# A three-layer vision kernel: a written order of pieces for each engine instead of turns

## What was changed

The turns are replaced by three strings, one for each of TensorE, ScalarE and VectorE. Each letter takes the next piece of a part: f front, s search, d dense, b back, r rows, x setup; all pairs of a part are one long generator. Pieces that held two waits are cut in two, empty pieces are dropped, GpSimd's program stays. So that pieces may come in any such order, some waits are new (free_bank, bank_read, turned, biased), and three tiles move: the turned probabilities take the place of qk, the turned sums that of q_exp, and sums_sb has its own tile. The sums of the last two chunks and their turning move from back to rows.

```diff
-PACE = (2, 3, 2, 2, 2, 0, 2, 2)
-EVEN = (0,) + (1,) * 12 + (0, 0, 1, 1, 1)
-ROWS_AT = (5, 8, 11, 14, 18)
+PE_ORDER = (
+    "xffxffffffffffffffffffffbffsffffffrsffrfdddfrffdfffdrddfffdfrdddrfdfrdddrdddrffffrdsfffrfddfddddfrff"
...
+DVE_ORDER = (
+    "fffxfxffffxfffffffffffffsssfssssfsssffssfsrssfssssssssssssdffddfddfdddfddfffffddfffddssfdsddrfsdssff"
+    "sdssddsffddssdsssdssdffddffddfddfffffrfffssfsdbbfsddbsbsffddssbsddsfbfddssddssbdsdssdrffbbbfbfbbdfdf"
+    "ffffddbbfdbdbbddddbbdbbddbffddrfdddsfsffsffsdssddsbbssddbsbfddfsddsfssbsddssfrbddfdfffbddbbbbbbfddfd"
...
-        def in_turns(*parts):
-
-            parts = list(parts)
-            while parts:
-                parts = [part for part in parts if next(part, "over") != "over"]
...
+        def in_order(order, **parts):
+
+            for letter in order:
+                assert next(parts[letter], "over") != "over", letter
+            for letter, part in parts.items():
+                assert next(part, "over") == "over", letter
...
-            def rows(p, at=ROWS_AT):
-                turn = 0
-                for c, first in enumerate(at):
-                    for _ in range(first - turn):
-                        yield
-                    take(p, c, (0,))
+            def rows(p):
+                for n in range(2):
+                    for c in range(4) if n == 0 else range(4, CHUNKS):
+                        for half in range(2):
+                            take(p, c, (half,))
+                            yield
+                    turn_sums(p, n)
                     yield
...
+            def free_bank():
+
+                if picked[0] > 0:
+                    eng.wait_ge(s_search, picked[0] + 2)
...
-            for i in range(1, pairs - 2):
-                in_turns(front(i + 2), dense(i), paced(search(i + 1, room=BB[2]), EVEN), back(i - 1), rows(i))
-            in_turns(search(pairs - 1), back(pairs - 3), rows(pairs - 2), dense(pairs - 2))
-            in_turns(back(pairs - 2), rows(pairs - 1), dense(pairs - 1))
-            in_turns(back(pairs - 1))
...
+            in_order(PE_ORDER, f=pairs_of(front), s=pairs_of(search, (0, 1)), d=pairs_of(dense), b=pairs_of(back),
+                     r=pairs_of(rows), x=setup())
...
-            def rows(p, at=ROWS_AT):
-                yield
-
+            def rows(p):
                 for n in range(2):
                     eng.wait_ge(s_search, p + 2 if p > 0 else n + 1)
                     eng.wait_ge(s_gu, CHUNKS + 2 * CHUNKS * p + n * CHUNKS)
...
-                    if n == 0:
-                        for _ in range(at[CHUNKS // 2 - 1] + 1):
-                            yield
+                    yield
...
+            in_order(DVE_ORDER, f=pairs_of(front), s=pairs_of(search, (0, 1)), d=pairs_of(dense), b=pairs_of(back),
+                     r=pairs_of(rows), x=setup())
```

More of the change, by code:

```diff
@@ new lines @@
+ACT_ORDER = (
+    "ffxffffffffffffffffffffbsffffffffssffdddfdddfddfffffddfdfffdfdddffddsddffddrrdffsdfffdfddfddfddfffff"
+    "drfffffrdddbfdbbfdbbbsddfbfddddfbsdbdbdfffffbbbfbdfrdrffbfffbddfdbdffffbbddbdddbddddbbrdddffrdfdfddf"
+    "fdffsdbbbffddbddbbsddfbddfdbffbddbbbbfbfrddbbfddfrdbdffffbddbddbdbddddbbrddrffdfdfdbdsdbbfddffffdfbs"
+    "dbdbffbffbddfffbddbbbbfbfrfffrbbdbdddbddbddbdddbddddbbrdddffrdfdfddffdffsdbbbffddbddbsddbfddfbdddbff"
+    "bddbbbbfbfrddbbfddfrdbdffffbddbddbdddbddrrdddbbdbdbbddffsdbbffbdffsddbfffdfbffbddbbbbbfddbrfbfffrfdb"
+    "dffffbddbddbdddbdddddbbddrrdddddbbdbdsddbbdbddsddbdddbddbddbbbbbddddbbdddbdddbrddrbdbdbdddbddddbdddd"
+    "ddddddddddrrddbbbddbbddbbddbbddbbbbbddbbdbdbbbbbbrrrrbbbbbbbbbbbbbbbbbbbbbb"
+)
@@ L183, in vit_tower_kernel @@
         prob_a = sb("prob_a", [P, 1024])
-        probT_a = sb("probT_a", [P, 1024])
+        probT_a = qk
         y_a = prob_a
-        yT_a = qk
+        yT_a = q_exp
         z_a = q_exp
@@ L444, in window_pair, with pairs_of @@
             return xw[:, gw * 512 + q * P:gw * 512 + (q + 1) * P]
-        def in_turns(*parts):
-            parts = list(parts)
-            while parts:
-                parts = [part for part in parts if next(part, "over") != "over"]
[L452 to L456, removed]
-                yield
+        def in_order(order, **parts):
[3 more added lines that the diff above has]
+                assert next(part, "over") == "over", letter
+        def pairs_of(part, first=()):
+            for p in range(pairs):
+                for made in ([part(p)] if p > 0 or not first else [part(0, n) for n in first]):
+                    yield from made
         def nth(p, part):
@@ L538, in front @@
                        .then_inc(s_qk, 1)
+                if turned[0] > 0:
+                    eng.wait_ge(s_dc, turned[0])
                 for gw in range(GW):
@@ L573, in front @@
                 for gw in range(GW):
+                    if gw == 4:
+                        yield
                     if gw % 4 == 0:
@@ L582, in front @@
                 for n in range(2):
+                    if n == 1:
+                        yield
                     eng.wait_ge(s_ytc, 2 * p + n + 1)
@@ L636, in front, with search @@
                         ins.then_inc(s_sim, 1)
-            def search(p, part=None, room=FB[1]):
-                for _ in range(TURN_AT):
-                    yield
+                yield
+            def search(p, part=None):
+                room = FB[3] if part is not None else BB[2]
                 eng.wait_ge(s_fw, nth(p, part))
+                if part is None and bank_read[0]:
+                    eng.wait_ge(*bank_read[0])
                 eng.nop(nofuse=True)
@@ L651, in search @@
                 ins.then_inc(s_ft, 1)
+                if part is None:
+                    picked[0] = p
+                yield
             def take(p, c, halves=(0, 1)):
@@ L715, in back @@
                 ins.then_inc(s_vt, 1)
+                bank_read[0] = s_e2, 2 * p + 2
                 yield
                 for h in range(NH):
+                    if h == 4:
+                        yield
                     eng.wait_ge(s_p2, 2 * p + h // 4 + 1)
+                    if h == 4:
+                        free_bank()
                     ins = eng.transpose(BB[1 + h // 4][:, h % 4 * P:(h % 4 + 1) * P], s2[:, h * P:(h + 1) * P],
@@ L742, in back @@
                 eng.nop(nofuse=True)
+                free_bank()
                 eng.transpose(BB[2][0:C, 0:P], xn_b[:, :], ident[:, :]).then_inc(s_xbt, 1)
+                bank_read[0] = s_xbtc, 2 * p + 1
                 yield
                 eng.wait_ge(s_xbtc, 2 * p + 1)
+                free_bank()
                 for m in range(2):
@@ L758, in back @@
                     m, half = n // 2, n % 2
+                    if n == 2:
+                        free_bank()
                     if n == 3:
+                        bank_read[0] = s_e3, 4 * p + 3
+                        yield
                         eng.wait_ge(s_e3, 4 * p + 1)
@@ L808, in back @@
                 ins.then_inc(s_ff2, 1)
+                yield
             def dense(p):
                 first = isinstance(p, int) and p == 0
-                for k in range(PIECES + 3):
+                for k in range(2, PIECES + 3):
                     if k >= 3:
@@ L825, in dense @@
                     if 2 <= k < PIECES + 2:
+                        if k >= 3:
+                            yield
                         eng.wait_ge(s_dw, PIECES * p + k - 1)
+                        if biased[0] > 0:
+                            eng.wait_ge(s_qkbc, biased[0])
                         eng.nop(nofuse=True)
@@ L838, in _, with setup @@
             eng.nop().then_inc(s_gu, CHUNKS)
-            def second():
-                for _ in range(7):
-                    yield
+            def setup():
                 eng.wait_ge(s_cs, 16)
[L845 to L850, removed]
-            for i in range(1, pairs - 2):
-                in_turns(front(i + 2), dense(i), paced(search(i + 1, room=BB[2]), EVEN), back(i - 1), rows(i))
-            in_turns(search(pairs - 1), back(pairs - 3), rows(pairs - 2), dense(pairs - 2))
-            in_turns(back(pairs - 2), rows(pairs - 1), dense(pairs - 1))
-            in_turns(back(pairs - 1))
+                yield
+                eng.wait_ge(s_cb, 16)
+                yield
+            in_order(PE_ORDER, f=pairs_of(front), s=pairs_of(search, (0, 1)), d=pairs_of(dense), b=pairs_of(back),
+                     r=pairs_of(rows), x=setup())
         @block.scalar
@@ L927, in front @@
                     copy(sims[:, n * 512:(n + 1) * 512], FB[1 - n][:, :], s_simc)
+                yield
             def search(p, part=None):
-                for _ in range(EXP_AT):
-                    yield
                 eng.wait_ge(s_fm, nth(p, part))
@@ L934, in search @@
                 eng.activation(fexp[:, hs, :], fin[:, hs, :], ACT.Exp).then_inc(s_fe, 1)
+                yield
                 if part == 0:
                     return
```

(87 more changed lines are left out.)

75 lines of the change are left out of this document (46 added, 29 removed).

## The computation

```python
h = L0_tok(x)                                   # windows of 8x8 pixels pooled into tokens by attention
h = h + L0_attn(layernorm(h))                   # attention with a relative bias
# product-key memory: the best 16 of 64 keys in two halves, then the best 16 of their sums
scores, idx = top_k(sim, 16)
final_scores, pk = top_k(scores[0][..., :, None] + scores[1][..., None, :], 16)
k = einsum('bnhk,bnhkd->bnhd', softmax(final_scores), keys_table[ind])
v = einsum('bnhk,bnhkd->bnhd', softmax(final_scores), values_table[ind])
h = h + causal_attention(q, k, v) @ Wo
h = h + L1_attn(layernorm(h))                   # differential attention, 16 heads of 16
h = h + L1_ffn(layernorm(h))                    # GELU network on the top half of tokens by a router
```

## The kernel as it stood

| | before |
|---|---|
| median of 3 runs | 1237.24 us (1233.76 to 1237.67) |
| profiled execution | 1233.29 us, span 1231.4 us |
| TensorE busy | 747.3 us, 61% of the span |
| VectorE busy | 817.4 us, 66% |
| ScalarE busy | 447.5 us, 36% |
| GpSimd busy | 786.1 us, 64% |
| chain that ended last | VectorE 44%, TensorE 26%, GpSimd 15%, issue 9%, ScalarE 4% |

### Profiler output for the unedited kernel

How to read it: one execution, slowest core, us unless ns; L and a number is a source line. 1 busy time by engine, 2 the same in 40 slices (tenths; PEclk the granted TensorE clock), 3 DMA queues, 4 the chain that set the end, 5 groups by cost and what they waited for, 6 DMA issues and landing times.

```text
span 1231.4 us, 18486 instructions
## 1 busy us (share of the span) xinstructions
PE 747.3 (61%) x6088; PEld 577.4 (47%) x6088; DVE 817.4 (66%) x3169; ACT 447.5 (36%) x1316; POOL 786.1 (64%) x781
## 2 busy tenths in 40 slices
PE   3414463677657666667579566866575764865263
PEld 2313242565446545556357445654464552654142
DVE  3378569658788787768776887787879770543024
ACT  1201112454534443344434452445243531632042
POOL 0007777574557777677777777777777777777600
PEclk9655656797878797788867787877786785877555
DMA  8301544111411151115111521111111111211100
GB/s 324 137 1 50 188 120 149 66 50 40 162 33 51 51 188 48 47 48 186 49 49 52 183 56 46 47 51 52 47 52 52 50 51 52 53 50 51 47 0 1
DMA packets 31790, 93.23 MB, mean 76 GB/s; under 512 B 13904, under 2 KB 13904, under 8 KB 28368
## 3 DMA queue, kind: packets, MB, share of 16 engines
q0 software_dynamic: 24576, 50.38, 15.0%
q1 hardware_dynamic: 4496, 35.65, 7.4%
q10 hardware_dynamic: 2624, 6.04, 1.4%
HBM read 91.76 MB, written 0.26 MB: 75 GB/s over the span
## 4 chain that ended last, share of the span: by engine, by line
DVE 44%; PE 26%; POOL 15%; issue 9%; ACT 4%; DMA 1%; DVEq 0%; ACTq 0%; POOLq 0%; SPq 0%
POOL gath L509 15%; DVE dense_s L1341 3%; PE front L821 3%; DVE dense_s L1334 3%; DVE fidx L1241 2%; DVE sims L1240 2%; PE back L710 2%; DVE topi_u L1310 2%; PE sums L666 2%; DVE sims L1238 2%; DVE topi_u L1302 2%; PE front L584 2%; DVE sims_b L1303 2%; DVE qsum L1112 2%; PE front L551 2%
## 5 line engine op out<-in xcount | busy, mean ns | idle before, releaser
L509 POOL DMA_INDIRECT gath<-in_table,idx_live x768 | 783.0, 1020 | 270.8 <-issue 225.0
L821 PE MATMUL front<-dense_t,table_live 128*128 128x128 f32 x1024 | 180.2, 332 | 34.4 <-ACT dense_t L860 34.1
L821 PEld LDWEIGHTS front<-dense_t,table_live 128*128 128x128 f32 x1024 | 160.5, 237 | 61.9 <-ACT dense_t L860 36.4
L1052 ACT ACTIVATE dense_e<-dense_s,bias 128x512 f32<-128x512 f32 x128 | 92.4, 722 | 133.1 <-DVE dense_s L1341 132.9
L666 PE MATMUL sums<-gath,w_live 128*32 128x128 f32 x1536 | 74.9, 330 | 62.6 <-DMA gath<-in_table,idx_live 56.7
L1334 DVE SCALAR_TENSOR_TENSOR dense_s<-dense_s,dense_e 128x512 f32<-128x512 f32 x128 | 87.1, 680 | 18.4 <-ACT dense_e L1052 17.8
L860 ACT ACTIVATE dense_t<-front 128x512 f32<-128x512 f32 x128 | 75.6, 590 | 62.5 <-PE front L829 61.8
L829 PE MATMUL front<-packed,dense_s 128*128 128x128 f32 x512 | 93.8, 315 | 0.0
L1341 DVE SCALAR_TENSOR_TENSOR dense_s<-dist 128x512 f32<-128x512 f32 x128 | 87.7, 685 | 4.8 <-PE front L829 4.6
L666 PEld LDWEIGHTS sums<-gath,w_live 128*32 128x32 f32 x1536 | 44.8, 128 | 80.0 <-DMA gath<-in_table,idx_live 53.6
L829 PEld LDWEIGHTS front<-packed,dense_s 128*128 128x128 f32 x512 | 74.9, 167 | 1.1 <-issue 1.1
(11 more groups left out here) (302 smaller groups left out, 1685.8 us busy)
## 6 DMA issues: line engine op xcount, KB each, us to landing
xw<-in_xw SPq DMA_DIRECT2D x16, 1024.0 KB, 6.7
xT<-in_xT SPq DMA_DIRECT2D x8, 2048.0 KB
gath<-in_table,idx_live POOLq DMA_INDIRECT x768
packed<-in_packed ACTq DMA_DIRECT2D x1, 1665.5 KB, 20.5
packed<-in_packed ACTq DMA_DIRECT2D x1, 1434.5 KB, 12.0
packed<-in_packed ACTq DMA_DIRECT2D x1, 490.0 KB, 6.5
out_h<-out_sb ACTq DMA_DIRECT2D x8, 32.0 KB, 1.5
table_live<-in_table SPq DMA_DIRECT2D x1, 0.5 KB, 26.9
```

The lines of the kernel that those rows point to most:

```text
L509: eng.indirect_dma_start(gath[:, slot(c, k), :], None, a["table"], bass.IndirectOffsetOnAxis(idx_live[:, side, t:t + 1], axis=0))\
L821: ins = eng.matmul(FB[3][:, h * P:(h + 1) * P], table_live[:, h, j + m, :], dense_t[:, m * P:(m + 1) * P], start=(j + m == 0), stop=(j + m ...
L1052: eng.activation(dense_e[:, :], dense_s[:, k % 3, :], ACT.Exp, bias=bias_of[p % 2][:, k // 8:k // 8 + 1])\
```

## Timing with the edit

Faster: a run takes 4.3% less time than it did.

The changed kernel takes 1184.29 us (1182.17 to 1186.64, four runs), beside 1236.63 us for the kernel before (1233.76 to 1237.67, four runs): the ratio is 0.957, 95% interval 0.953 to 0.960. Its profiled execution took 1186.64 us, with a span of 1184.8 us.

What follows compares the result with a forecast made beforehand. GpSimd's stream of row gathers was taken to bound the kernel. Savings of 42 us in steady pairs, some 22 us where pairs 1 and 2 start and about 3 us at the end gave 1237 - 67 = 1170 us, range 1130 to 1220.

Steps and rivals of the forecast that it cites:

- this bound: Whole kernel: the stream of row gathers on GpSimd, 93.1 to 1164.0 us, 1071 us for 768 gathers.
- this direction: Whole kernel: faster, chance 0.8, against same at 0.06 and slower at 0.14.
- the floor of the gathers: Whole kernel: 768 gathers at 1.25 us want 960 us; 93 + 960 + 67 gives at least 1120 us.
- the 111 us above that for losses: Gather stream: 111 us lost beyond 960 us, only 36.7 us of it named as waits for TensorE, the rest spread.
- 42 us from six steady pairs: Steady pairs: about 124 us each instead of 131, 7 us over six pairs, 42 us saved.
- 22 us where pairs 1 and 2 start: Starts of pairs 1 and 2: some 22 us won back.
- The first gather: Start of the stream: stays near 93 us, as search still follows front(0).
- The end: End of the kernel: about 3 us saved, as pieces are finer there.
- The sum of 67: Whole kernel: total predicted saving of 67 us, taken from 1237 to give 1170 us.
- 83% of it at a shorter period: Steady pair: 120 us a pair needs VectorE 83% busy, possible, but not with its present waits.
- the half of a pair: Search on VectorE: done between the two weight spreads of the pair before, so indices come half a pair early.
- The way to the other side: Fixed order blocks on its head piece, VectorE and TensorE waits feed each other: pair 138 us, about 1280 us; slower 0.14.

## Review

### Why the prediction was right in its time and wrong in its terms

**The cause of the outcome.** The kernel is 52 us faster (1236.6 to 1184.3 us) because the written order no longer lets GpSimd's gathers starve. Their stream, from the first gather's start to the last's, fell from 1070.9 to 1019.0 us; in it the waits for ring slots fell from 36.7 to 0.6 us and those for indices from 16.2 to none, 52.3 us together. It is the order: the new code with the old order took 1238.8 us, the time of before. The prediction had named this bound and this direction, and its range of 1130 to 1220 us around 1170 holds the result.

**Two latenesses, one behind the other.** Before, pair 1's gathers filled the ring at 293 us and stood until TensorE freed slots by its takes (a take multiplies half a chunk of gathered rows); and the indices of pair 2 came only at 390.5 us. Putting the takes of pair 1 early removed the named waits and changed nothing (1239.2 us), as GpSimd then stood 37.3 us for the indices. Early indices without early takes were not run; in the kernel before GpSimd waited only 0.58 us for those of pair 2, so little was to be had there by them alone. With both search and takes early in every stage of the old turns, the kernel took 1211.8 us, about half of the gain. The rest is a stream that is another 17 us shorter (1019.0, 1036.3) and an end 14.5 us shorter (65.8, 80.3), less 6.7 us of a later first gather; which pieces of the written order bring these was not taken apart.

**The step that failed: the floor of the gathers.** The prediction took 1.25 us a gather from 16 starts in 20 us, so 960 us for 768 and, with 93 us ahead and 67 behind, a floor of 1120 us. It held the 111 us above that for losses, of which it could name 36.7 us as waits. The trace of the kernel before splits them otherwise: 52.9 us are waits (36.7 for ring slots, 16.2 for indices), and 58.0 us are gathers that last longer than their median of 944 ns (783.0 us in sum for 768). The first kind a new order could take, and it took nearly all. The second, which the prediction put at nothing, stayed, 55.0 us of 780.0:

```profile
L509 POOL DMA_INDIRECT gath<-in_table,idx_live x768 | 783.0, 1020 | 270.8 <-issue 225.0
L528 POOL DMA_INDIRECT gath<-in_table,idx_live x768 | 780.0, 1016 | 238.6 <-issue 228.5
```

The two lines are of the kernel before and after (busy, mean ns | idle before). So with GpSimd hardly waiting for anybody the stream still takes 1019 us, 1.33 us a gather, and the forecast floor of 1120 us is out of reach of any order that leaves the mean gather at 1016 ns: with 100 us ahead and 66 us behind the stream, 1185 is already all of it. The 20 us from which the rate was read were a stretch in which few gathers are lengthened (15.43 us busy for 16, 964 ns each); in 120 us the changed kernel starts 91 to 93.

**So the terms were misplaced, and their errors cancelled in part.** The prediction wanted 42 us from six steady pairs, 131 us each down to 124. They gave 9.4 us (773.0 before, 763.6 after). Only pairs 2 to 4 had repeated every 131 us (391.0 to 784.9 us); they came down to 127 (355.4 to 737.0) and gave 12.2 us. Pairs 5 to 7 already took 126 us each before, and lost 2.9. It wanted 22 us where pairs 1 and 2 start, and there lay 42.5. The first gather came 6.9 us later, which the prediction had set at zero: 3.9 us are front pieces of pair 1 that VectorE now puts into the first search, and the other 3.0 us lie ahead of that search, which began as late with the old order in the new code (70.1 us, for 67.1 before). The end gave 1.6 us of 3. The sum of 67 fell to 46.6 us of span; that the time still came within 14 us of the forecast is partly luck.

**What held.** VectorE is busy for 98.06 of 122 us in a steady pair, 80%, where the prediction asked 83% of it at a shorter period. The indices come early: those of pair 2 lie ready for 51 us before they are used and those of the other pairs for 16 to 42, though not for the half of a pair, some 63 us, that it said. The way to the other side, a fixed order that blocks on its head, was real as a mechanism: with search early in the old turns, one misplaced set of takes cost 35 us (1246.8 against 1211.8 us). In the written order of the change GpSimd waited 0.6 us for TensorE and nothing for indices, so it did not show there.

**Why a gather costs 1.33 us.** It takes 944 ns in the median and some 300 ns pass between two, but it takes 1016 ns in the mean, because some are lengthened while VectorE runs operations that read two SBUF tensors. With the dense operations replaced by reductions that read one, VectorE as busy as before, the mean fell to 976 ns and the kernel to 1165.3 us. Those reductions also write less, but it is the reading: in the changed kernel eight gathers start under operations that read at most one SBUF tensor and write 512 or 1024 elements a partition, and none is over 3 ns longer than the median. The Trainium skill (SBUF — State Buffer, Who interferes with whom) says that a VectorE instruction with two SBUF inputs contends with a GpSimd instruction that reads SBUF, since its second input comes through an interface that both share. The run with one input agrees: 30.7 us less gather time.

How much longer a gather gets can be read in the timeline of the changed kernel (start, length, what), GpSimd first:

```profile
615.09 0.94 POOL L528 DMA_INDIRECT gath<-in_table,idx_live  x1 [0.30 <-issue]
616.33 1.09 POOL L528 DMA_INDIRECT gath<-in_table,idx_live  x1 [0.30 <-issue]
617.73 0.94 POOL L528 DMA_INDIRECT gath<-in_table,idx_live  x1 [0.31 <-issue]
618.98 1.13 POOL L528 DMA_INDIRECT gath<-in_table,idx_live  x1 [0.30 <-issue]
620.41 1.18 POOL L528 DMA_INDIRECT gath<-in_table,idx_live  x1 [0.30 <-issue]
```

```profile
615.92 0.68 DVE L1416 SCALAR_TENSOR_TENSOR dense_s<-dense_s,dense_e 128x512 f32<-128x512 f32 x1
616.52 0.69 DVE L1425 SCALAR_TENSOR_TENSOR dense_s<-dist 128x512 f32<-128x512 f32 x1
618.00 0.69 DVE L1416 SCALAR_TENSOR_TENSOR dense_s<-dense_s,dense_e 128x512 f32<-128x512 f32 x1 [0.79 <-ACT dense_e L1130]
618.60 0.68 DVE L1425 SCALAR_TENSOR_TENSOR dense_s<-dist 128x512 f32<-128x512 f32 x1
620.08 0.69 DVE L1416 SCALAR_TENSOR_TENSOR dense_s<-dense_s,dense_e 128x512 f32<-128x512 f32 x1 [0.79 <-ACT dense_e L1130]
```

The gathers of 616.33, 618.98 and 620.41 start while such an operation runs, with 0.27, 0.30 and 0.36 us of it left, and are 0.15, 0.19 and 0.24 us long beyond the median: each time 0.11 to 0.12 us less than was left. That of 617.73 meets one only from 618.00 on and is not lengthened. So a gather waits out what is left of the operation some 0.12 us after its own start. The whole trace of the changed kernel bears this out: 201 gathers start at least 0.07 us into an operation with two SBUF inputs that still has 0.13 us or more to run, and in 197 of them the lengthening is within 0.01 us of what was left of it 0.125 us after their start. These 201 hold 48.2 of the 55.0 us. The Trainium skill (SBUF — State Buffer, SBUF: two separate sides) calls the shared ports an exclusive lock: whichever instruction starts first has them for its whole length, and the other fully blocks. For the gather the trace agrees: it is blocked for the rest of the operation, which is less than its whole 0.68 us.

### What to carry to other kernels

A stream on one engine that feeds the rest is judged by its gaps, pair by pair: when it is full but for one stretch, that stretch is the gain, and the steady rate is not. A wait that the trace names may hide a second one right behind it; before an order is changed for it, look when the next thing that the stream needs would have been there (here the indices, at 390.5 us, though the ring filled at 293). Work that consumes such a stream must stand early enough to free its buffers and late enough not to block its engine: putting TensorE's takes two and a half turns later was worth 35 us. And a floor is not the rate of the stream's best stretch: here the mean gather, at 1016 ns for a median of 944, kept 55 us that no wait showed.

### What was not expected of the hardware

Gathers on GpSimd slow down by what VectorE reads, not by how busy it is: mean 1016 ns beside two-input dense operations, 976 ns beside one-input reductions of about the same length, at 828.0 and 825.7 us of VectorE. A gather that starts under a two-input operation lasts longer by what is left of it 0.125 us later (197 of 201 within 0.01 us), so where gathers fall against such operations sets their price. And a stall of 33.2 us in pair 1 of a stream that is full costs 29.8 us at the end of the kernel, some 900 us later, though no other engine is busy for more than 70% of the span.
